# Interleaving a 16-head attention's score and context rounds with its value projection

### What does this kernel compute?

```python
q = (x @ wq).reshape(B, S, N_HEADS, D_KV)
k = (x @ wk).reshape(B, S, N_HEADS, D_KV)
v = (x @ wv).reshape(B, S, N_HEADS, D_KV)
scores = jnp.einsum('bqhd,bkhd->bhqk', q, k)
...
scores = scores + bias
weights = jax.nn.softmax(scores.astype(jnp.float32), axis=-1).astype(scores.dtype)
context = jnp.einsum('bhqk,bkhd->bqhd', weights, v).reshape(B, S, N_HEADS * D_KV)
return context @ wo
...
h = _layernorm(h + _L0_attn_ref(h, L0_attn_wq, L0_attn_wk, L0_attn_wv, L0_attn_wo, L0_attn_rel_emb), axis=-1)
```

### What does the change do?

The scores of round 0 now run right behind the queries' and keys' products; the four pieces (32 matmuls each) of the scores of rounds 1 and 2 and of the contexts of round 0 stand behind single value products. Contexts of rounds 1 and 2 follow the last value product, then three weight batches, the output projection, and the other six batches. The values' products use two banks instead of four and only ScalarE copies them. The bias product moves behind n = 13, the rounding of the feed-forward weights on VectorE into the softmax rounds. Buffers move so that three transposed probability tiles fit.

```diff
@@ -230,12 +230,28 @@
-TURNW = {2: range(0, 4), 3: range(4, 9)}
 KV_LAG = 3
-QUANT, ROUND = {5: 0, 11: 1, 17: 2}, {13: 0, 19: 1, 25: 2}
+QUANT = {3: 0, 7: 1, 11: 2}
 PV_POOL = 0
 LAST, EARLY = 35.0, 3
 QK_BANKS = (2, 3, 5, 6)
+NQK, NV = 16, 2 * NT
+ROUNDS, PIECES = NT // 2, 4
+
+
+def attention_order():
+
+
+    order = [("scores", 0, x) for x in range(PIECES)]
+    behind = {0: [("scores", 1, 0), ("scores", 1, 1)], 1: [("scores", 1, 2), ("scores", 1, 3)],
+              3: [("scores", 2, 0), ("scores", 2, 1)], 4: [("scores", 2, 2), ("scores", 2, 3)],
+              8: [("contexts", 0, 0)], 9: [("contexts", 0, 1)], 10: [("contexts", 0, 2)], 11: [("contexts", 0, 3)]}
+    for n in range(NV):
+        order += [("V", n, 0)] + behind.get(n, [])
+    return order + [("contexts", u, x) for u in (1, 2) for x in range(PIECES)]
+
+
+EXP_BEHIND = {0: 0, 3: 1, 7: 2}
...
-        take = area(FREE_AT)
-        pexp = take(2 * NH * 32)
-
-        pT = [take(2 * NH * 32).rearrange("p (a t c x) -> p a t c x", a=2, t=2, c=8) for _ in range(2)]
-        smask = take(2 * NH * 30)
-        take = area(29024)
+        smask = place_at(ATTN, 2 * NH * 30)
+        pexp = place_at(0, 2 * NH * 32)
+
+        pT = [place_at(1024 * (u + 1), 2 * NH * 32).rearrange("p (a t c x) -> p a t c x", a=2, t=2, c=8) for u in range(ROUNDS)]
+        take = area(28704)
...
-            return (2 if b < FFN_BATCHES else 0) + b % 2
+            return b % 2
...
-            return copy(V[:, t, hf * 512:(hf + 1) * 512], bank(2 + n % 4))
+            t, hf = (n - NQK) // 2, n % 2
+            return copy(V[:, t, hf * 512:(hf + 1) * 512], bank(6 + n % 2))
+
+        def ctx_bank(u, q):
+
+            return (0, 1, 6, 7)[q] if u == 1 else 2 + q
...
@@ -1066,24 +1086,25 @@
             pool.wait_ge(tok_end_act, 1)


-            for k in range(KC):
-                pool.wait_ge(v_hi, k + 1)
-                split(w_v[:, k], w_v_hi[:, k]).then_inc(v_lo, 1)
             for x in (qT, kT):
                 groups = x.rearrange("p k (g x) -> p k g x", x=32)
                 nc.gpsimd.memset(groups[:, :, 0:FULLG + 1, GI * S:32], 0.0).then_inc(qk_pads, 1)
                 nc.gpsimd.memset(groups[:, :, FULLG + 1:NG, :], 0.0).then_inc(qk_pads, 1)
+            for k in range(KC):
+                pool.wait_ge(v_hi, k + 1)
+                split(w_v[:, k], w_v_hi[:, k]).then_inc(v_lo, 1)
             for i in range(3):
                 w, scales = ffn_matrix(i)
                 pool.wait_ge(ffn_scale, i + 1)
                 nc.gpsimd.tensor_tensor(w, w, ffn_inv[:, scales].unsqueeze(2).to_broadcast([P, NB, QB]),
                                         ALU.mult).then_inc(ffn_over, 1)
+            pool.wait_ge(qkv_mm, NQK)
+            nc.gpsimd.memset(pexp, 0.0).then_inc(pexp_zero, 1)
+            for i in range(3):
+                w, scales = ffn_matrix(i)
                 pool.wait_ge(ffn_rounded, i + 1)
                 nc.gpsimd.tensor_tensor(w, w, ffn_abs[:, scales].unsqueeze(2).to_broadcast([P, NB, QB]),
                                         ALU.mult).then_inc(ffn_quant, 1)
-
-            pool.wait_ge(qkv_mm, 28)
-            nc.gpsimd.memset(pexp, 0.0).then_inc(pexp_zero, 1)

             for i, (w, hi) in enumerate(((upT, upT_hi), (gateT, gateT_hi))):
                 pool.wait_ge(ug_hi_set, i + 1)
@@ -1245,68 +1266,83 @@
                 if n >= 4:
                     pe.wait_ge(qkv_kept_dve if n % 2 else qkv_kept_act, (n - 4) // 2 + 1)
                 qk_product(pe, n, bank(2 + n % 4), EARLY, S).then_inc(qkv_mm, 1)
-            n = 16
-
-            pe.wait_ge(ld_small, 16 * 6)
-            for j in range(S):
-                m = pe.matmul(bank(6, NH, j * NH), onehot[0:32, j * P:(j + 1) * P], relb[0:32, :], start=True, stop=True)
-            m.then_inc(bias_mm, 1)
-            pe.wait_ge(v_lo, KC)
-            for t in range(NT):
-                for hf in range(2):
-                    pe.wait_ge(qkv_kept_dve if n % 2 else qkv_kept_act, (n - 4) // 2 + 1)
-                    slots, cols = slice(t * P, (t + 1) * P), slice(hf * 512, (hf + 1) * 512)
-                    product3(pe, rounded, bank(2 + n % 4), [(hT[:, k, slots], hT_lo[:, k, slots]) for k in range(KC)],
-                             [(w_v_hi[:, k, cols], w_v[:, k, cols]) for k in range(KC)]).then_inc(qkv_mm, 1)
-                    n += 1
-            pe.wait_ge(qkv_kept_act, n // 2)
-            pe.wait_ge(qkv_kept_dve, n // 2)
-
-            pe.wait_ge(bias_ready, 1)
+                if n == 13:
+                    pe.wait_ge(ld_small, 16 * 6)
+                    for j in range(S):
+                        m = pe.matmul(bank(6, NH, j * NH), onehot[0:32, j * P:(j + 1) * P], relb[0:32, :], start=True, stop=True)
+                    m.then_inc(bias_mm, 1)
+            pe.wait_ge(qkv_kept_act, NQK // 2)
+            pe.wait_ge(qkv_kept_dve, NQK // 2)
             pe.wait_ge(qk_pads, 4)

-            def scores(u):
+            def piece(u, x):
+
+                return list(product((2 * u, 2 * u + 1), range(8)))[x * 16 // PIECES:(x + 1) * 16 // PIECES]
+
+            def values(n):
+                if n == 0:
+                    pe.wait_ge(v_lo, KC)
+                    pe.wait_ge(bias_ready, 1)
+                if n >= 2:
+                    pe.wait_ge(qkv_kept_act, NQK // 2 + n - 1)
+                t, hf = n // 2, n % 2
+                slots, cols = slice(t * P, (t + 1) * P), slice(hf * 512, (hf + 1) * 512)
+                product3(pe, rounded, bank(6 + n % 2), [(hT[:, k, slots], hT_lo[:, k, slots]) for k in range(KC)],
+                         [(w_v_hi[:, k, cols], w_v[:, k, cols]) for k in range(KC)]).then_inc(qkv_mm, 1)
+
+            def scores(u, x):
                 if u >= 2:

                     pe.wait_ge(score_read, u - 1)
-                for t in (2 * u, 2 * u + 1):
-                    for c in range(8):
-                        for q in range(4):
-                            sl = slice(t * P + q * 32, t * P + (q + 1) * 32)
-                            for par in range(2):
-                                r = par * DK
-                                m = pe.matmul(score_blocks(u)[q * 32:(q + 1) * 32, par * 16 + t % 2 * 8 + c, :],
-                                              qT[r:r + DK, c, sl], kT[r:r + DK, c, sl], start=True, stop=True)
-                m.then_inc(score_mm, 1)
-
-            def contexts(u):
+                for t, c in piece(u, x):
+                    for q in range(4):
+                        sl = slice(t * P + q * 32, t * P + (q + 1) * 32)
+                        for par in range(2):
+                            r = par * DK
+                            m = pe.matmul(score_blocks(u)[q * 32:(q + 1) * 32, par * 16 + t % 2 * 8 + c, :],
+                                          qT[r:r + DK, c, sl], kT[r:r + DK, c, sl], start=True, stop=True)
+                if x == PIECES - 1:
+                    m.then_inc(score_mm, 1)
+
+            def contexts(u, x):
                 pe.wait_ge(pT_ready, u + 1)
-                if u >= 1:
-
-                    pe.wait_ge(ctx_kept_act, u)
-                    pe.wait_ge(ctx_kept_dve, u)
-                for t in (2 * u, 2 * u + 1):
-                    for c in range(8):
-                        for q in range(4):
-                            rows = slice(q * 32, (q + 1) * 32)
-                            for par in range(2):
-                                r, h = par * DK, 2 * c + par
-                                m = pe.matmul(bank(4 + q, 32, t % 2 * 256 + c * 32)[r:r + DK, :],
-                                              V[rows, t, h * DK:(h + 1) * DK], pT[u % 2][rows, par, t % 2, c, :],
-                                              start=True, stop=True)
-                m.then_inc(ctx_mm, 1)
-
-            for u in range(NT // 2 + 1):
-                if u < NT // 2:
-                    scores(u)
-                for b in TURNW.get(u, ()):
-                    if b == 0:
-
-                        pe.wait_ge(ffn_quant, 3)
-                        pe.wait_ge(score_read, 2)
-                    turn_batch(pe, b)
-                if u >= 1:
-                    contexts(u - 1)
+
+                pe.wait_ge(qkv_kept_act, NQK // 2 + min(4 * (u + 1), NV))
+                if u == 0:
+
+                    pe.wait_ge(score_read, 2)
+                elif u == 1:
+                    pe.wait_ge(score_read, 3)
+                    pe.wait_ge(qkv_kept_act, NQK // 2 + NV)
+                else:
+                    pe.wait_ge(ctx_kept_act, u - 1)
+                    pe.wait_ge(ctx_kept_dve, u - 1)
+                for t, c in piece(u, x):
+                    for q in range(4):
+                        rows = slice(q * 32, (q + 1) * 32)
+                        for par in range(2):
+                            r, h = par * DK, 2 * c + par
+                            m = pe.matmul(bank(ctx_bank(u, q), 32, t % 2 * 256 + c * 32)[r:r + DK, :],
```

(117 more changed lines are left out.)

### Where does the old version spend its time?

How to read it: one execution, slowest core, us unless ns; L and a number is a source line. 1 busy time by engine, 2 the same in 40 slices (tenths; PEclk the granted TensorE clock), 3 DMA queues, 4 the chain that set the end, 5 groups by cost and what they waited for, 6 DMA issues and landing times.

```text
span 544.1 us, 9999 instructions
## 1 busy us (share of the span) xinstructions
PE 444.0 (82%) x3939; PEld 386.2 (71%) x3939; DVE 338.3 (62%) x779; ACT 207.2 (38%) x410; POOL 157.6 (29%) x128
## 2 busy tenths in 40 slices
PE   2999999999999896399754878586317969998996
PEld 2789999989978694198644767486206638996896
DVE  2464785794885675436275326768887577878343
ACT  1353455454447444021101321134860254752330
POOL 1362237247329400064600020200241200082540
PEclk9999999999999996679955579699576996997699
DMA  8945400000402200230000000950000000000000
GB/s 326 341 147 189 176 1 1 1 2 1 154 1 75 101 1 0 77 94 2 1 5 2 4 2 24 269 121 1 0 0 1 0 1 1 0 1 2 0 20 30
DMA packets 21965, 29.61 MB, mean 54 GB/s; under 512 B 9424, under 2 KB 17520, under 8 KB 21920
## 3 DMA queue, kind: packets, MB, share of 16 engines
q1 hardware_dynamic: 21920, 28.98, 16.6%
HBM read 28.32 MB, written 0.66 MB: 53 GB/s over the span
## 4 chain that ended last, share of the span: by engine, by line
PE 72%; DVE 16%; issue 5%; ACT 4%; DMA 2%; POOL 0%; SPq 0%; DVEq 0%; ACTq 0%
PE psum L348 42%; PE psum L1459 4%; PE psum L1317 4%; PE psum L1136 3%; PE psum L1373 3%; PE psum L1294 2%; PE psum L1218 2%; DMA at<-in_x_dram 2%; PE psum L1387 1%; PE psum L1152 1%; PE psum L740 1%; PE psum L1434 1%; PE psum L1227 1%; PE psum L1278 1%; PE psum L1236 1%
## 5 line engine op out<-in xcount | busy, mean ns | idle before, releaser
L348 PE MATMUL psum<-at,at 118*128 118x256 f32 (+7 forms) x1482 | 262.6, 335 | 4.9 <-DVE at L1716 1.6
L348 PEld LDWEIGHTS psum<-at,at 128*128 128x128 f32 (+1 forms) x1482 | 230.6, 201 | 20.4 <-DVE at L2129 2.7
L1010 POOL TENSOR_TENSOR at<-at,at 128x384 fp32r<-128x384 f32 (+6 forms) x46 | 65.6, 1446 | 257.1 <-ACT at L1562 51.3
L1716 DVE TENSOR_TENSOR at<-psum,at 118x512 fp32r<-118x512 f32 x45 | 31.0, 689 | 18.6 <-ACT at L1474 18.2
L1052 POOL TENSOR_TENSOR at<-at,at 128x256 f32<-128x256 f32 x28 | 21.1, 753 | 57.4 <-ACT at L1482 57.2
L1533 ACT COPY at<-psum 128x512 f32<-128x512 f32 x36 | 21.1, 585 | 31.6 <-PE psum L348 31.1
L1474 ACT CAST at<-psum 118x512 fp32r<-118x512 f32 x45 | 26.5, 591 | 16.5 <-PE psum L1136 15.8
L1136 PE MATMUL psum<-ident,at 128*118 128x128 f32 x180 | 28.1, 283 | 1.3 <-POOL at L1027 0.6
L1027 POOL COPY at<-at 128x1764 f32<-128x1764 f32 x12 | 19.9, 1660 | 27.3 <-PE psum L1136 14.6
L740 PE MATMUL psum<-ident,at 128*128 128x128 f32 (+1 forms) x74 | 15.7, 386 | 14.2 <-ACT at L749 14.1
L1482 ACT COPY at<-psum 128x256 f32<-128x256 f32 x36 | 13.4, 372 | 36.3 <-PE psum L348 36.2
(11 more groups left out here) (249 smaller groups left out, 678.3 us busy)
## 6 DMA issues: line engine op xcount, KB each, us to landing
at<-in_x_dram SPq DMA_DIRECT2D x6, 2016.0 KB, 9.0
at<-in_L_attn_wq_dram SPq DMA_DIRECT2D x1, 1024.0 KB, 4.8
at<-in_L_attn_wk_dram SPq DMA_DIRECT2D x1, 1024.0 KB, 6.9
at<-in_L_attn_wv_dram SPq DMA_DIRECT2D x1, 1024.0 KB, 5.0
at<-in_L_attn_wo_dram SPq DMA_DIRECT2D x1, 1024.0 KB, 7.1
at<-in_L_ffn_gate_w_dram SPq DMA_DIRECT2D x2, 512.0 KB, 7.8
at<-in_L_ffn_up_w_dram SPq DMA_DIRECT2D x2, 512.0 KB, 8.7
at<-in_L_ffn_down_w_dram SPq DMA_DIRECT2D x1, 1024.0 KB, 7.5
```

Of the source, the lines that this page charges most:

```text
L348: m = pe.matmul(out, rounded(l), rounded(r), start=(n == 0), stop=(n == len(terms) - 1))
L1010: return nc.gpsimd.tensor_tensor(rounded(w), w, rounded(hi), ALU.subtract)
L1716: nc.vector.tensor_tensor(rounded(xT_lo[i % XT][0:CK, :]), bank(i % 2)[0:CK], rounded(xT[i % XT][0:CK, :]), ALU.subtract).then_inc(turned_ ...
```

### What were the times without the change?

| what | value |
|---|---|
| median of 3 executions | 548.21 us (546.88 to 550.14) |
| profiled execution, its own time | 546.17 us |
| its span in the profile | 544.1 us |
| TensorE busy (matmuls) | 444.0 us, 82% of the span |
| VectorE busy | 338.3 us, 62% |
| ScalarE busy | 207.2 us, 38% |
| mean granted TensorE clock | 0.874 |
| chain that ended last: TensorE / VectorE / issue / ScalarE | 72% / 16% / 5% / 4% |

### What was predicted before the run?

TensorE was taken to set the end: 68.3 us up to the output projection become 54.4, 13.9 less; 2.8 given back and 2 for lower clock leave about 9 net, so 539 us, range 531 to 546.

### What happened to the run time?

Change in run time: -3.0%.

The changed kernel took 531.0 us (median of 4 executions, 530.6 to 534.4) against 548.3 us before (546.9 to 550.1): ratio 0.970, 95% interval 0.965 to 0.975, or 17.3 us less. The spans of the two profiled executions differ by 14.9 us (544.1 and 529.2).

A forecast was written before the change was run, and what follows sets the result against it.

The forecast's parts named there:

- Mechanism: TensorE, values to output projection: instructions are brought up while long matmuls run, so most pauses of about 2 us vanish inside the mixture.
- The reach of that store: Small matmuls behind the values: a first burst of 235 records ran without a pause in 2.16 us, taken as instructions brought up.
- The sum up to the output projection: From first scores to output projection: 54.4 us instead of 68.3, 13.9 less.
- First scores 4.4: Start of the stretch: first scores take 4.4 us, as from 267.69 to 272.1 before.
- mixture 31: Value products with score and context pieces: 31 us, from 16.9 values, 5.2 scores, 4.1 contexts, 5 leftover pauses.
- bare contexts 15: Behind the last value product: two bare context rounds with their pauses take 15 us.
- last copies 1: Between first scores and output projection: the last copies take 1 us.
- batches 3: Ahead of the output projection: three weight batches at 0.94 us each, 3 us.
- Value products at the lower clock: Value products inside small matmuls may run at half of 2.4 GHz: 2 us in the likeliest case, 14 us if throughout.
- Given back behind the output projection: Six weight batches, 5.7 us, stand where TensorE had 3.0 us until its next step: 2.8 us lost.
- the move of six batches: Six weight batches go behind the output projection, leaving three at 3 us in the stretch ahead of it.
- Softmax beside it: Rounds before the change: TensorE waits for softmax; VectorE's chain of about 8 us a round should fit beside the new stretch.

### Why the prediction fell eight microseconds short of the gain

I forecast 539 us; 531.0 were measured, a gain of 17.3 us.

**Main cause of the result.** Small matmuls that follow one another make TensorE stop until its next 256 instructions are there; value products set between them fill that time. With all value products ahead of the rounds, and everything else of the change kept, the kernel took 544.8 us, 13.8 more than the changed kernel's 531.0 and 0.997 of the kernel before. In the traces, whose spans differ by 12.2 us, 11.3 us lie between the start of the attention and the output projection (62.7 against 51.4 us), and 9.5 of these 11.3 are idle time at issue. Against the kernel before, TensorE's pauses at issue fell from 17.9 to 10.8 us and its waits for ScalarE and VectorE from 4.3 to 0.5, and 5.7 us of weight batches moved behind the projection, most of which came back there. That the pauses are the arrival of instructions is read from three things: with all value products first, each of the 11 pauses ended 2.2 to 2.6 us behind the start of a packet of 16 KB; 768 instructions more brought three packets more; and in the changed kernel the first pauses of the mixture lie 127 and 128 records apart, with long and short matmuls counted alike.

**Mechanism: right.** I argued that instructions come up ahead while long matmuls run and that most pauses vanish in the mixture. They did: TensorE was busy 26.9 of 29.0 us there.

The Trainium skill, "Runtime: NRT & Kernel Launch", section "Instruction fetch mechanics", says that an engine's store is refilled in blocks of 16 KiB, 256 instructions, while the current one runs. By that rule a stretch holds 128 matmuls with their weight loads; the traces agree, with stretches of 126 to 128 and packets of 16 KB. The same section of the Trainium skill calls the cost of a block's edge mostly hidden; here it is about 1 to 2.4 us in bare rounds and at most 0.9 us in the changed kernel's mixture, and the measurement decides.

**The reach of that store: too generous in what I took from it.** A burst of 235 records behind the values had made me think of pauses hidden ahead of time. With whole rounds of 256 records between the value products, the kernel took 538.4 us, 7.4 more than with pieces of 64 to 128 records. No burst at full pace was longer than 235 records, less than two blocks of 256 instructions, so the fineness of the mixture is part of the gain. With the score pieces spread one to a product the last pauses in the mixture went (9.0 instead of 10.8 us at issue in all), though the kernel, at 533.4 us, was no faster.

**The sum up to the output projection: mis-sized by 3.0 us.** From the first scores to the output projection I forecast 54.4 us for what took 51.4. First scores 4.4, measured 4.4; mixture 31, measured 29.0, since 5 us of leftover pauses were 2.1 of idle time; bare contexts 15, measured 15.3; last copies 1, measured 0, since weight batches start at once behind the contexts and cover them; batches 3, measured 2.7.

**Value products at the lower clock: this step failed, by 2 us; that they cost nothing was in part luck.** I charged half clock for some of them because the bare rounds before ran at 0.50. The mixture's granted clock was 1.00 throughout, as in the first scores ahead of it; only the bare contexts behind it fell, to 0.61. But with all nine weight batches put back, where TensorE's instructions are the same up to this point, the first value product ran at 0.58 and took 2.77 us instead of 1.66, and with the score pieces spread evenly the first two took 2.51 and 1.96. So 1.1 us of the charge did come up in other kernels; what sets it is not shown.

**Given back behind the output projection: nearly the right size, 2.3 us for a forecast of 2.8, by another path.** I took 3.0 us of idle time from six batches of 5.7 us (which makes 2.7). But the batches took 3.8 us, and a wait for ScalarE's last copy 0.7: TensorE's next step, the transpose for a global maximum, came only 1.3 us later than before. Another 1.1 us fell behind it, where one VectorE instruction on 128x256 took 3.39 us; before, one such instruction there took 2.32. No run says why.

I had also counted the move of six batches as a gain of its own. With all nine batches put back ahead of the projection, the first feed-forward product came 84.9 us behind the first scores against 84.6: the move is worth next to nothing by itself, as the projection then took 17.4 us instead of 18.6 and 2.3 us less went behind it. That kernel was 5 us slower for reasons outside this stretch, 3.6 of them behind it at a lower granted clock.

**Softmax beside it: a minor part, and misread.** I wrote that TensorE waited for softmax in the rounds before the change; in the 68.3 us of the attention it did so for 0.6 us, and its idle time was the pauses. With softmax left out of the kernel that has all value products first, 2.4 us came back (544.8 to 542.4), not the 13.8 that separate it from the changed one. Its chain on VectorE was nearly covered already.

**What is left.** These terms make 5.5 of the 8 us between the forecast of 539 and 531.0; another 0.4 are the small differences around the attention (projection, start, tail). The other 2 are open: the medians are 17.3 us apart, the profiled spans, from which the terms are read, 14.9. My range, 531 to 546, held the time only at its edge, and that it did is luck; the error was charging doubtful costs at their full size in the likeliest case.

### What carries over to other kernels?

When hundreds of small matmuls follow one another, look for idle time at issue that returns after every 128 records: here the bound was then the instructions, 256 in about 3.6 us, and neither data nor arithmetic. Long matmuls that are due anyway belong between them, finely enough that every 256 instructions hold about 3.6 us of work; whole rounds between the products gave about half the gain here (538.4 us), and a mixture finer still than the changed kernel's gave nothing more (533.4 us). Before crediting work that was moved off the path, follow it to where it lands: six batches moved here gained 3.8 us ahead of the projection and lost 3.5 in and behind it.

### What did the runs show of the hardware?

- The pause is the rest of a nearly fixed time: stretches of 126 to 128 records that took 1.3, 1.5 and 2.2 us began 3.4 to 4.0 us apart, and one packet of 16 KB came per 3.9 us. Each pause of that kernel ended 2.2 to 2.6 us behind the start of a packet.
- A packet holds 256 instructions: 768 more on TensorE's list raised the packets from 32 to 35.
- However long the matmuls ahead (5.7, 12.4, 16.7 us), the first burst of small matmuls at full pace was never over 235 records, that is 470 instructions.
- A semaphore increment between small matmuls is dear: 768 of them, one ahead of every second record, took the 1,536 records from about 43 to 121 us, 0.1 us for each increment.
- The granted clock in the first 20 us of the feed-forward products was 0.92 and 0.93 in four kernels (the changed one and those with whole rounds, with even pieces and with all value products first), and 0.79 and 0.77 in two (all batches put back; no softmax). From there to the end the latter two took 196.2 and 196.9 us, the four 192.6 to 194.2; no run here says what decides it.
